# A decoder megakernel on one core: cross attention's layer norm moved into the scan's opening, output products split by heads, the distances' store taken out of the meeting, value products widened

### Which function is being tuned?

```
x = x + mamba(layernorm(x))            # conv over 4 tokens, scan of 16 states per channel, gate, W_out, its own norm
x = x + cross(layernorm(x), ctx)       # 16 heads of 16; 77 keys from ctx; softmax; Wo
x = x + fp4_ffn(layernorm(x))          # blockwise quantised gate, up and down products
x = x + cosine_attention(layernorm(x)) # 8 heads of 64, l2-normed q and k, exp, row sums, Wo
x = x + dtw_align(ctx, layernorm(x))   # 77 x 1024 distances, dynamic time warping, backtracking
x = x + expert_attention(layernorm(x)) # 16 experts, gated q, k, v and o, causal softmax
```

### What was edited?

Five edits are made together.

1. **Layer norm of cross attention inside the scan's opening.** VectorE calls `norm_x` for cross attention between the convolution and the splitting of B and C (a function `between` is handed to `front_dve`), GpSimd its `norm_pool` ahead of the start of `y`. TensorE transposes the tiles through banks 6 and 7, two tiles at a time, and waits for `zT_ready` before it uses a bank again; before the query product it waits for `split_ready` (banks 0 and 1). ScalarE copies pair by pair. Its wait for `u_ready` moves behind the four copies of the queries, and so does the copy of the values (L820).
2. **Six heads' outputs first.** `cosine_out_pe` is called for chunks 0 to 2 (heads 0 to 5, three quarters of its records) right after the long loop, and for chunk 3 after the mamba output product.
3. **Distances not waited for at the meeting.** The distances now lie in the weights' slot. The wait for their store stands at the head of the next `batch_sp`, ahead of the loads of weights into that slot, and once ahead of the alignment. `d_stored` is no longer cleared at the meeting, and counts on.
4. **Wide value products.** The value product of head h streams the columns of four heads, h to h+3 (68 columns instead of 17), and writes them all; the product of head h+1 overwrites the three heads to the right with its own. Three heads of zeros are added behind the 16.
5. With 4, one more memset on VectorE for these zeros.

```diff
                 own.bring(a.activation(soft[:, m, :], soft[:, m, :], ACT.Ln, bias=1.0), dt_parts, m + 1)
-            a.wait_ge(u_ready, DC)
...
-        def front_dve(v, own):
+        def front_dve(v, own, between=None):
...
+            if between is not None:
+                between()
             for j in range(2):
                 v.wait_ge(bc_psum, j + 1)
...
-        def front_pool(g):
+        def front_pool(g, between=None):
             norm_pool(g, 0, of_scan)
+            if between is not None:
+                between()
...
-        v_ones = r.take(XH, XD + 1, rows=S2)
+        BESIDE = 4
+        v_ones = r.take(XH + BESIDE - 1, XD + 1, rows=S2)
...
-                    last = pe.matmul(psum[:, 6, hd * (XD + 1):(hd + 1) * (XD + 1)], probsT[0:S2, k % 2, hd, :],
-                                     v_ones[0:S2, hd, :], start=True, stop=True)
+                    last = pe.matmul(psum[:, 6, hd * (XD + 1):(hd + BESIDE) * (XD + 1)], probsT[0:S2, k % 2, hd, :],
+                                     v_ones[0:S2, hd:hd + BESIDE, :].rearrange("p h x -> p (h x)"), start=True, stop=True)
...
-        def cross_act(a, own):
-            a.wait_ge(v_psum, 1)
-            a.activation(v_ones[0:S2, :, 0:XD], psum[0:S2, 5, 0:D].rearrange("p (h x) -> p h x", x=XD),
-                         ACT.Copy).then_inc(v_ready, 1)
+        def cross_act(a, own, scan):
             for m in range(DC):
                 for n in range(2):
                     a.wait_ge(q_psum, 2 * m + n + 1)
                     a.activation(qT[:, m, n * HALF:(n + 1) * HALF], psum[:, 2 * m + n, :], ACT.Identity,
                                  bias=bq[:, m:m + 1]).then_inc(q_ready, 1)
+            if scan:
+                a.wait_ge(u_ready, DC)
+            a.wait_ge(v_psum, 1)
+            a.activation(v_ones[0:S2, 0:XH, 0:XD], psum[0:S2, 5, 0:D].rearrange("p (h x) -> p h x", x=XD),
+                         ACT.Copy).then_inc(v_ready, 1)
...
-        def cosine_out_pe(pe):
-            pe.wait_ge(o_normed, CH)
+        def cosine_out_pe(pe, chunks):
+            pe.wait_ge(o_kept, 2 * CH - 1)
+            pe.wait_ge(o_normed, 2 * (chunks[-1] + 1))
             for k in range(NT):
...
-                for c in range(CM):
+                for c in chunks:
...
-        dist = r.take(T, rows=S2)
+        dist = Region(weights, slot_at).take(T, rows=S2)
...
             def batch_sp(b):
+                sp.wait_ge(d_stored, 16 * (b + 1))
                 for kept, loaded in ffn_kept:
...
-                sp.wait_ge(d_stored, 16)
                 end_batch()
...
                 cross_kv_pe(pe)
-                transpose_z(pe, j, lambda k: pe.wait_ge(z_ready, NT * j + k + 1))
+                for g in range(NT // 2):
+                    if g >= 2:
+                        pe.wait_ge(zT_ready, 4 * j + g - 1)
+                    transpose_z(pe, j, lambda k: pe.wait_ge(z_ready, NT * j + k + 1), pairs=(g,),
+                                first_bank=6 + g % 2 - g)
+                if scan:
+                    pe.wait_ge(split_ready, 1)
                 cross_pe(pe, own, j)
...
                 loop_pe(pe, True, scan)
+                cosine_out_pe(pe, (0, 1, 2))
                 if scan:
                     scan_out_pe(pe, True)
-                cosine_out_pe(pe)
+                cosine_out_pe(pe, (3,))
...
-                    front(b + 1)
                     j += 1
-                norm_x(v, own, b, 0, j, own_stats=True)
+                    front(b + 1, lambda: norm_x(v, own, b, 0, 1, own_stats=True))
+                else:
+                    norm_x(v, own, b, 0, 0, own_stats=True)
                 cross_dve(v, own, b, 1, j + 1)
```

More of the change, by code:

```diff
@@ L853, in cross_dve @@
         def cross_dve(v, own, b, next_n, next_j):
-            own(v.memset(v_ones[0:S2, :, XD:XD + 1], 1.0))
+            own(v.memset(v_ones[0:S2, 0:XH, XD:XD + 1], 1.0))
+            own(v.memset(v_ones[0:S2, XH:, :], 0.0))
             v.wait_ge(k_psum, 1)
@@ L1080, in cosine_pe @@
             pe.wait_ge(cv_ready, NT)
-        def cosine_out_pe(pe):
-            pe.wait_ge(o_normed, CH)
+        def cosine_out_pe(pe, chunks):
+            pe.wait_ge(o_kept, 2 * CH - 1)
+            pe.wait_ge(o_normed, 2 * (chunks[-1] + 1))
             for k in range(NT):
                 o = psum[:, k // 2, (k % 2) * D:(k % 2 + 1) * D]
-                for c in range(CM):
-                    last = pe.matmul(o, att_all[:, c, k * P:(k + 1) * P], cwo[:, c, :], start=c == 0, stop=c == CM - 1)
-                if k % 2:
+                for c in chunks:
+                    last = pe.matmul(o, att_all[:, c, k * P:(k + 1) * P], cwo[:, c, :],
+                                     start=c == 0 and k % 2 == 0, stop=c == CM - 1 and k % 2 == 1)
+                if k % 2 and chunks[-1] == CM - 1:
                     last.then_inc(cos_psum, 1)
@@ L2343, in batch_act @@
             own.bring(a.activation(c_minus2, ctxT[:, b, :, :], ACT.Copy, scale=-2.0), ctx_copied, 1)
-        batch_sems = (pe_own.num, d_stored.num)
+        batch_sems = (pe_own.num, d_ready.num)
+        assert d_stored.num == d_ready.num + 1
         def finish_sp(sp):
@@ L2434, in _ @@
             batch_sp(B - 1)
+            sp.wait_ge(d_stored, 16 * (B + 1))
             finish_sp(sp)
@@ L2496, in batch @@
                     j += 1
-                keep_zT(a, j)
-                cross_act(a, own)
+                for g in range(NT // 2):
+                    keep_zT(a, j, pairs=(g,), first_bank=6 + g % 2 - g)
+                cross_act(a, own, scan)
                 ffn_act(a, own, j + 1)
@@ L2522, in batch @@
                 if scan:
-                    front_pool(g)
+                    front_pool(g, lambda: norm_pool(g, 0))
                     j += 1
-                norm_pool(g, 0)
+                else:
+                    norm_pool(g, 0)
                 cross_pool(g, b, 1, NT * (j + 1))
@@ L2553, in _, with front @@
             v.wait_ge(inputs_in, 16 * B)
-            def front(b):
+            def front(b, between=None):
                 own(v.memset(xs[:, :, 0:D_CONV - 1], 0.0))
                 norm_x(v, own, b, 0, 0, own_stats=True, to=of_scan)
-                front_dve(v, own)
+                front_dve(v, own, between)
             def batch(b, scan):
```

1 line of the change is left out of this document (added).

### What did one profiled run look like?

The page is one execution under the profiler, slowest core; times in us unless marked ns, Lnnn a source line. Parts: engine busy times, 40 slices in busy tenths (PEclk is TensorE's granted clock), DMA queues, the critical chain, the costliest instruction groups (busy, mean ns, idle before and its releaser), DMA issues.

```text
span 3475.9 us, 37333 instructions
## 1 busy us (share of the span) xinstructions
PE 2823.5 (81%) x12264; PEld 1619.9 (47%) x12264; DVE 2446.9 (70%) x4928; ACT 1342.4 (39%) x2454; POOL 618.4 (18%) x426
## 2 busy tenths in 40 slices
PE   3225989996889997789997988982158999999998
PEld 2003764444665344565444764331025656556564
DVE  6996587986587996578997487005766676676766
ACT  2323316753325772323773325552551131221313
POOL 2443000341100332100233000001000040130404
PEclk9558799998789998789998789996567999999999
DMA  5001000101000001000010000005010000000000
GB/s 153 0 0 43 1 1 7 25 19 48 1 1 5 21 19 54 0 1 1 19 25 33 21 1 7 22 22 118 0 15 17 1 13 1 1 13 1 13 1 13
DMA packets 57627, 65.86 MB, mean 19 GB/s; under 512 B 27756, under 2 KB 46689, under 8 KB 56801
## 3 DMA queue, kind: packets, MB, share of 16 engines
q1 hardware_dynamic: 57441, 63.51, 6.8%
HBM read 45.22 MB, written 9.88 MB: 16 GB/s over the span
## 4 chain that ended last, share of the span: by engine, by line
PE 60%; DVE 25%; issue 5%; ACT 3%; POOL 3%; DMA 1%; DVEq 1%; SPq 0%; POOLq 0%; ACTq 0%
PE psum L1704 13%; PE psum L383 8%; DVE arena L542 5%; PE psum L931 4%; PE psum L786 3%; PE psum L766 3%; PE psum L1764 3%; PE psum L1045 3%; DVE arena L537 3%; PE psum L949 2%; PE psum L373 2%; PE psum L374 2%; PE psum L1087 2%; PE psum L777 2%; PE psum L269 2%
## 5 line engine op out<-in xcount | busy, mean ns | idle before, releaser
L1704 PE MATMUL psum<-weights,arena 128*128 128x384 f16 x3072 | 534.0, 328 | 5.2 <-DVE arena L2060 4.2
L383 PE MATMUL psum<-arena,weights 128*128 128x512 f32 (+1 forms) x1024 | 523.0, 593 | 5.0 <-ACT arena L458 5.0
L458 ACT ACTIVATE arena<-psum,minus_scale 128x512 f32<-128x512 f32 x512 | 350.3, 685 | 217.2 <-PE psum L383 215.4
L2063 DVE SCALAR_TENSOR_TENSOR arena<-psum,arena 128x384 f32<-128x384 f32 x480 | 295.9, 616 | 193.1 <-PE psum L1704 183.0
L1704 PEld LDWEIGHTS psum<-weights,arena 128*128 128x128 f16 x3072 | 303.9, 99 | 193.7 <-issue 7.6
L597 POOL TENSOR_TENSOR arena<-arena 128x1024 f32<-128x1024 f32 x128 | 273.7, 2138 | 601.0 <-DVE arena L542 600.4
L542 DVE TENSOR_TENSOR_SCAN arena<-weights,arena 128x1026 f32<-128x1026 f32 x128 | 293.9, 2296 | 19.5 <-ACT weights L451 3.8
L246 POOL TENSOR_SCALAR shifted<-mean_var 128x4 f32<-128x4 f32 x40 | 9.9, 248 | 1340.2 <-DVE mean_var L223 1339.7
L1939 POOL TENSOR_TENSOR arena<-arena 128x512 f32<-128x512 f32 x112 | 147.5, 1320 | 510.0 <-ACT arena L1878 499.4
L383 PEld LDWEIGHTS psum<-arena,weights 128*128 128x128 f32 (+1 forms) x1024 | 166.1, 163 | 98.7 <-ACT arena L458 12.1
L451 ACT ACTIVATE weights<-arena,weights 128x512 f32<-128x512 f32 x256 | 169.2, 712 | 102.8 <-DVE arena L542 102.8
(11 more groups left out here) (321 smaller groups left out, 4965.9 us busy)
## 6 DMA issues: line engine op xcount, KB each, us to landing
arena<-arena SPq DMA_DIRECT2D x64, 128.0 KB, 2.3
arena<-head_inv SPq DMA_DIRECT2D x32, 256.0 KB, 3.3
weights<-in_qkv SPq DMA_DIRECT2D x2, 3072.0 KB, 17.0
weights<-gate_upT_kept SPq DMA_DIRECT2D x4, 1408.0 KB, 6.1
x_all<-in_x SPq DMA_DIRECT2D x4, 1024.0 KB, 12.3
weights<-in_cWkv SPq DMA_DIRECT2D x4, 1024.0 KB, 10.4
out<-x_all SPq DMA_DIRECT2D x4, 1024.0 KB, 4.5
weights<-downT_kept SPq DMA_DIRECT2D x4, 640.0 KB, 7.0
```

Of the source, the lines that this page charges most:

```text
L383: pe.matmul(psum[0:rows, 3 + turn % 2, :], value_and_ones(kt, hd), expd[:, i % 2, :], start=kt == 0, stop=kt == NT - 1).then_inc(pv2_done, 1)
L458: a.activation(expd[:, i % 2, :], psum[:, i % 3, :], ACT.Exp, bias=minus_scale[:, :], scale=SCALE / QK ** 2).then_inc(exp_done, 1)
L1704: last = pe.matmul(psum[:, n % PROJ_BANKS, 0:W3], zT_parts[:, of_z, c, k * P:(k + 1) * P], w_parts[:, c, e, of_w, :], start=c == 0 and j == 0,
L2063: step_ = v.scalar_tensor_tensor(qkv[:, k, :], src, router_w[:, k, e:e + 1], qkv[:, k, :], ALU.mult, ALU.add)
```

### How fast was the old version?

| | |
|---|---|
| median of three runs | 3477.31 us (3476.78 to 3477.78) |
| the profiled execution | 3479.86 us, span 3475.9 us |
| TensorE busy (matmul), loads | 2823.5 us (81%), 1619.9 us (47%) |
| VectorE, ScalarE, GpSimd busy | 2446.9 us (70%), 1342.4 us (39%), 618.4 us (18%) |
| mean granted clock of TensorE | 0.882 |
| value products L786 | 1024 records, 135.1 us busy |
| scores of cross attention L766 | 256 records, 124.7 us busy |
| cosine output products L1087 | 256 records, 63.1 us busy |

### What happened to the run time?

The kernel now needs 3.1% less time.

The changed kernel took **3369.14 us** (median of four runs, 3365.73 to 3370.55), the kernel before, in the same session, 3477.55 us (3476.78 to 3478.68): a ratio of 0.9687, 95% interval 0.967 to 0.9703. That is 108.4 us less; the forecast was 99 us less and 3378 us. The profiled executions differ by 107.0 us in their spans (3475.9 and 3368.8).

What follows compares the result with a forecast made beforehand. The chain ran 60% through TensorE and 25% through VectorE, so shortening TensorE's waits or stage-end work counts. 31.5 + 10.8 + 8 + 11.2 + 38, less 0.4, gives 99.1 us off: median 3378 us, range 3357 to 3417.

Steps and rivals of the forecast that it cites:

- The opening: Scan opening, three bodies: layer norm hidden in VectorE's wait, query product earlier; 10.5 us each, 31.5 us in all.
- The closing: After the long loop: output products of finished heads fill TensorE's idle time; 10.8 us in three bodies, 8 in the last.
- the discount from 3.8 to 3.6 us for a low clock: Closing of each loop body: 3.8 us possible by VectorE's own work, 3.6 taken; bounds 2 and 3.8.
- The meeting: Store of the distances at four meetings: the landing goes, the issue stays; 2.8 us each, 11.2 us.
- The widening: Cross attention's value products at 68 columns: no added price, TensorE's clock stays up; 38 us, bounds 0 and 50.
- at 2.4 GHz a tile would take 9.4: Cross attention at full clock: 9.4 us per tile instead of 11.7, saving at most 45 us over four batches.
- the forecast's slow edge: The forecast's own slow end, 3400 us: the clock holding in half of cross attention's tiles.
- the 2 us per batch for a slow first tile: Cross attention: each batch's first tile still starts at 1.2 GHz while VectorE works on first scores; 2 us less gain.
- The last body: Opening of the last body: the copy of the values, now behind the query copies, costs 0.4 us.
- that the clock does not hold at all: Rival, cross attention: widening fails to keep the clock up, 38 us fall away; 3416 us, chance 0.13.
- unhidden loads: Rival, value products: each record pays 0.05 us more for streaming, clock gives nothing; 3466 us, chance 0.04.
- draining writes: Rival, value products: overlapping writes wait for each other, 0.275 us a record, 167 us more; 3583 us, chance 0.04.

Runs made afterwards that it cites:

- seven heads: The changed kernel with value products 119 columns wide (BESIDE 7 instead of 4): 3351.78 us, ratio 0.9636.
- the later quantisation: On the 119-column kernel, VectorE's FFN quantisation of tiles 0 to 3 one tile later, each piece cut in two around that tile's weighing: 3335.36 us.
- the earlier copies: On the 3335.36 us kernel, two pairs of cross attention's transposes and their ScalarE copies moved ahead of the logarithms in the loop bodies' opening: 3331.65 us.

### Why was the prediction right, point by point?

- **What bounds it** held: each edit paid where TensorE had waited, or where its clock was down.
- **The opening**, 31.5 us: 33.6 in the trace, 36.0 by the run that undoes it. The chain of steps is the predicted one (layer norm inside VectorE's wait, then ScalarE behind its logarithms). Counted from the key products, the query product came (878.25 - 858.08) - (837.67 - 829.91) = 12.4 us earlier in the second body, for 12.1 forecast, and the price for a low clock, 1.2 us, was 8.14 - 7.55 = 0.6. The copy of the values cost its 0.37 us. Of VectorE's wait 2.22 us were left, not about 1, since the layer norm filled 6.6 us of it instead of 7.73.
- **The closing**, 10.8 and 8 us: 12.3 and 9.1 in the traces, 21.4 together when undone. In the loop bodies VectorE's four groups follow each other without a wait, as forecast: the last starts 778.60 - 773.72 = 4.88 us behind the first (forecast 4.95). What was mis-sized is the discount from 3.8 to 3.6 us for a low clock: 4.0 to 4.2 came, more than the upper bound of 3.8. In the last body the 64 records took 14.18 us at clock 1.00, not 16.00 at a mean of 0.88 as before; the 9.92 us of idle time no longer stood ahead of them.
- **The meeting**, 11.2 us: 11.1 when undone, but by luck in part. At the meetings themselves 8.7 us come back when the edit is undone, and 9.4 went with it, 2.1 to 2.6 each instead of 2.8; the rest of the 11.1 is scatter of other stages. What the forecast did not see is the jump behind the first two meetings, 3.44 us in the kernel before and 3.87 in the changed one at the first; it did not get shorter.
- **The widening**, 38 us: 36 to 37. Its price was 0, as L737 had said, up to 119 columns. The Trainium skill's page "TensorE: Matmul & The Clock Gate" (Part 3, The mechanism) says in its list of what overlaps that a load overlaps running products only where the row groups differ; the paragraph ahead of that list also lets a load run ahead into a background weight buffer. The records of 0.114 us with 119 columns, against 0.111 with 17, disagree with the list: load and columns lie beside each other here.
- **How the 38 us came about** was not as forecast. The step "at 2.4 GHz a tile would take 9.4" was right in size (9.15), but it was meant for every tile but a batch's first, and a clock that holds in half of the tiles stood at the forecast's slow edge. Half is what came: from tile 0 to tile 5 the four batches took 234.3 us and take 201.2, 33.1 less instead of 37. The two last intervals of each batch gave nothing (0.8 us more), since a last tile behind fast ones waits for VectorE, which the forecast did not see (13.1 us in the third and the last body against 10.7). That the sum is 40.3 is owed to what the forecast put at 1: 3.7 us ahead of the first value products and 4.4 behind the last. That the total fits is luck: with seven heads, where the clock holds in all of these tiles, the same stretch takes 182.8 us, so a clock that holds is worth 51.5 us there and not 37. Of the difference, the 2 us per batch for a slow first tile did not come (9.11 us with seven heads), and a tile takes 9.15 us instead of 9.4. That the clock held in only half of the tiles nearly made up for it.
- **The last body**, -0.4 us: -1.6. The kernels here with the same instructions at this place need 14.6 to 17.4 us from its key product to its first scores; the difference goes with the clock of that stretch, which was 0.88 on average in the run with 14.6 us and 0.71 in the changed kernel with 17.3. The query product itself makes up 0.9 us of it (7.03 and 7.92). What the copy costs here no run shows.
- **The rivals**: that the clock does not hold at all is excluded by the tiles at 1.00, though in 11 of 24 intervals it still fell; unhidden loads and draining writes by 3.61 us for the 32 records.

### What carries over to other kernels?

Where an engine is listed busy, look at its clock by stretches: products that do little behind their weight loads can be widened. Here their pace stayed at 0.111 to 0.114 us a record up to 119 columns and rose to 0.147 at 170, and what paid was not the product itself but what ran behind it at the full clock. Put work into another engine's wait, and name the engine that is late next; here it was ScalarE in the opening, and VectorE in the closing and in the last tile. An order that cost nothing in the slow kernel cost some 14 us here once its neighbours were fast, so test reorderings again after each gain.

The best kernel of the study, with all five edits, seven heads and the later quantisation, takes 3335.36 us (3331.65 with the earlier copies), 142 us less than the kernel before.

### What did the runs show that was not expected?

- TensorE's clock fell while TensorE was listed busy for 12.20 of 12.41 us, in the kernel before (stretch from the first to the second tile's value products, second body):

```profile
900.17:912.58 12.41, 12.20 (x63) 10.13 (x63) 5.91 (x7) 3.77 (x6) 0.00 (x0) 0.72 0.00 0
```

  The Trainium skill's page "TensorE: Matmul & The Clock Gate" (Part 1, HAM oscillation — how this bites in real kernels) lays such swings to idle gaps between bursts of products. Here there is no such gap: TensorE idles 0.2 us in that stretch. What came before each fall, in all 32 tiles of the kernel before, is a run of narrow value products. Widening them to 119 columns, with values or with zeros, ended it in all tiles but the last of each batch.
- With the same instructions the clock rises and falls at other places in each execution of a stage: with 68 columns the tiles at 1.00 are other ones in each body, and whole stages move by 1 to 3 us. Edits worth less than that can't be read from one trace.
- The jump to the next body stands in the chain with 2.9 to 3.9 us of "issue" on VectorE after the first two meetings, at which the loop goes back to its start. After the third, where the loop ends, VectorE starts 0.85 us behind the issue of the store in the changed kernel. So the jump goes with the loop and not with the meeting. Why it takes so long is not shown, and no run here tried to shorten it.
